# Seven half-block products for all three gates of a gated graph layer

## The diff under test

Each of the two products, weights by h and weights by agg, is halved inside: by feature chunk, by row chunk of the gate weights and by node half. Seven block products cover r, z and n alike, and each is made with h and with agg: 7 x 2 x 3 gates x 3 parts = 126 matmuls of 256 columns per item. The sums of h (`th`) and of agg (`ta`) are separate. The r and z parts share the banks `a_ps`, `b_ps`, `p_ps`; the candidate's h part and agg part lie side by side in `an_ps`, `bn_ps`, `pn_ps`, and the copies and sums between the banks are made for both sets. The weights and their sums are made and split for this layout ahead of each layer.

```diff
--- before.py
+++ after.py
-        hn_ps = [bank(f"hn_ps{j}", [P, N], F32) for j in range(DC)]
-        in0_ps = bank("in0_ps", [P, N], F32)
-        in_ps = [in0_ps[:, :], agg_ps[:, 1, :]]
-
-
-        prod_ps = [t[:, :, :].rearrange("p c t -> p (c t)") for t in (a_ps, b_ps, p_ps)]
-        prod_ps += [t[:, :] for t in (hn_ps[0], hn_ps[1], in0_ps)]
+        an_ps = bank("an_ps", [P, DC, HN], F32)
+        bn_ps = bank("bn_ps", [P, DC, HN], F32)
+        pn_ps = bank("pn_ps", [P, DC, HN], F32)
...
+            def agg_high_first(p, q):
+
+                act.wait_ge(agg_ready, halves(p, q, 0))
+                act.activation(c12_sb[:, :], agg_ps[:, 0, HN:N], ACT.Copy,
+                               scale=AGG_SCALE / H_SCALE).then_inc(c12_ready, 1)
+                act.activation(agg_hi[:, 0, 0:HN], agg_ps[:, 0, 0:HN], ACT.Copy,
+                               scale=AGG_SCALE / H_SCALE).then_inc(agg_hi_ready, 1)
+
...
             def item(p, q, first, last):
                 l, m = q // 2, q % 2
-                agg_high(p, q)
-                act.wait_ge(z1_sig, halves(*before(p, q), DC - 1))
+                ended = before(p, q)
+                act.wait_ge(rz21_ready, items(*ended))
+                r_gate(b_ps, 1, 0)
+                agg_high_first(p, q)
+                act.wait_ge(n21_ready, items(*ended))
+                th24_high(p, q)
+                ta_high(p, q, T1)
+                agg_high_second(p, q)
+                act.wait_ge(pre_ready[1][0], items(*ended))
+                act.wait_ge(pre_ready[1][1], items(*ended))
+                tanh(1)
+                ta_high(p, q, T2)
+                z_gate(b_ps, 1, 0)
+                act.wait_ge(z_sig[1][0], items(*ended))
                 copy_m1(p, q)
-                t_high(p, q, 1)
-                t_high(p, q, 2)
+                copy_m1n(p, q)
                 copy_m5(p, q)
-                state_hi(*before(p, q), first)
-                t_high(p, q, 3)
+                ta_high(p, q, T4)
+                copy_m5n(p, q)
+                ta_high(p, q, T3)
                 if l == LAYERS - 1 and not last:
                     ln_hi(p + 1, m)
+                state_hi(*ended, first)
...
+            def ta_sum(p, q, k, src, scale, other, op):
+
+                dve.scalar_tensor_tensor(out=ta_sb[:, k, :], in0=src, scalar=scale * AGG_SCALE / H_SCALE, in1=other,
+                                         op0=ALU.mult, op1=op).then_inc(ta_ready[k], 1)
+
+            def ta1_sum(p, q):
+
+                dve.wait_ge(c12_ready, items(p, q))
+                dve.wait_ge(agg_hi_ready, halves(p, q, 0))
+                ta_sum(p, q, T1, agg_ps[:, 0, 0:HN], -1.0, c12_sb[:, :], ALU.add)
+
...
             def item(p, q, first, last):
                 l, m = q // 2, q % 2
+                ended, coming = before(p, q), following(p, q)
+                early = first and q < ITEMS - 1
                 ahead = q in (1 if first else 0, 3) and not last
+                offset = q in (2 if first else 1, 4) and not last
                 g = q // 2
-                dve.wait_ge(t_lo_ready, sums(*before(p, q), 3))
-                dve.wait_ge(agg_hi_ready, halves(p, q, DC - 1))
-                t32_sum(p, q)
-                low_aggs(p, q)
-                renew(*before(p, q))
-                t4_sum(p, q)
+                dve.wait_ge(ta_lo_ready[T1], items(*ended))
+                ta1_sum(p, q)
+                dve.wait_ge(n21_ready, items(*ended))
+                gate_n(*ended, 1, 0, bn_ps)
+                pre_n(*ended, 1, 0, bn_ps)
+                low_agg(p, q, 0)
+                dve.wait_ge(ta_lo_ready[T2], items(*ended))
+                ta2_sum(p, q)
+                low_agg(p, q, 1)
+                dve.wait_ge(ta_lo_ready[T4], items(*ended))
+                ta4_sum(p, q)
+                dve.wait_ge(ta_lo_ready[T3], items(*ended))
+                ta3_sum(p, q)
+                weigh(*ended, first)
+                renew(*ended, first)
+                shared_sum(p, q)
+                if q < ITEMS - 1 or not last:
+                    dve.wait_ge(th13_lo_ready, items(p, q))
+                    th13_sum(*coming, early)
+                shared_sum_n(p, q)
+                dve.wait_ge(n11_ready, items(p, q))
+                gate_n(p, q, 0, 0, an_ps)
+                pre_n(p, q, 0, 0, an_ps)
+                if offset:
+                    ln_offset(p + 1, (q - 1) // 3 if not first else (q - 2) // 2)
+                corner_sum(p, q)
+                corner_sum_n(p, q)
+                if q < ITEMS - 1 or not last:
+                    dve.wait_ge(th24_lo_ready, items(p, q))
+                    th2_sum(*coming, early)
+                dve.wait_ge(c22n_ready, items(p, q))
+                gate_n(p, q, 1, 1, c22n_sb)
+                if q < ITEMS - 1 or not last:
+                    th4_sum(*coming, early)
+                if q in (1, 2) and not first:
+                    dve.wait_ge(xo_loaded[q - 1], loads(p - 1))
+                    dve.wait_ge(fin_summed, graphs(p - 1, q - 1))
+                    add_half(q - 1, 0)
+                pre_n(p, q, 1, 1, c22n_sb)
                 if ahead:
                     dve.wait_ge(x_loaded[g], loads(p + 1))
                     ln_statistics(g)
-                if l == LAYERS - 1 and not last:
-                    dve.wait_ge(adj_loaded[m], loads(p + 1))
-                    make_mask(m)
-                if ahead:
                     dve.wait_ge(ln_stats, SC * graphs(p + 1, g))
-                shared_sum(p, q)
+                dve.wait_ge(n12_ready, items(p, q))
+                gate_n(p, q, 0, 1, pn_ps)
+                pre_n(p, q, 0, 1, pn_ps)
                 if ahead:
                     ln_mean_var(g)
                     dve.wait_ge(ln_aggr, SC * graphs(p + 1, g))
                     ln_eps(g)
+                if l == LAYERS - 1 and not last:
+                    dve.wait_ge(adj_loaded[m], loads(p + 1))
+                    make_mask(m)
+                if q in (1, 2) and not first:
+                    add_half(q - 1, 1)
                 if first and q % 2 == 1 and l + 1 < LAYERS:
-                    make_forms(l + 1)
-                if q in (1, 2) and not first:
-                    add_out(p - 1, q - 1)
-                if first and q == 2:
-                    split_layer_lo(2)
-                gates(p, q)
-                if ahead:
-                    ln_offset(p + 1, g)
-                if q < ITEMS - 1 or not last:
-                    dve.wait_ge(t1_lo_ready, items(p, q))
-                    t1_sum(*following(p, q))
-                    weigh(p, q)
-                else:
-                    add_out(p, 0)
...
+            def weigh_block(dst, slots, gates, w_hi, w_lo, x_hi, x_lo, start=False):
+
+                for s, g in zip(slots, gates):
+                    pe.matmul(dst[:, s, :], w_hi[:, g, :], x_hi, start=start and s == slots[0], stop=False,
+                              skip_group_check=True)
+                    pe.matmul(dst[:, s, :], w_hi[:, g, :], x_lo, start=False, stop=False, skip_group_check=True)
+                    last = pe.matmul(dst[:, s, :], w_lo[:, g, :], x_hi, start=False, stop=True, skip_group_check=True)
                 return last
 
...
+                    pe.wait_ge(r_sig[0][0], items(*ended))
+                    pe.wait_ge(z_sig[0][0], items(*ended))
+                    rz(a_ps, wh_hi, wh_lo, A11, *h11, begin=True)
+                    pe.wait_ge(r_sig[0][1], items(*ended))
+                    pe.wait_ge(z_sig[0][1], items(*ended))
+                    pe.wait_ge(th13_lo_ready, items(p, q))
+                    rz(p_ps, wh_hi, wh_lo, S1, *th[T1], begin=True)
+                    pe.wait_ge(pre_ready[0][0], items(*ended))
+                    cand_h(an_ps, A11, *h11, begin=True)
+                    pe.wait_ge(agg_lo_ready, halves(p, q, 0))
+                    rz(a_ps, wxh, wxl, A11, *a11).then_inc(m1_ready, 1)
+                    pe.wait_ge(pre_ready[0][1], items(*ended))
+                    cand_h(pn_ps, S1, *th[T1], begin=True)
+                    pe.wait_ge(ta_lo_ready[T1], items(p, q))
+                    rz(p_ps, wxh, wxl, S1, *ta[T1]).then_inc(m5_ready, 1)
+                    cand_a(an_ps, A11, *a11).then_inc(m1n_ready, 1)
+                    pe.wait_ge(m1_copied, items(p, q))
+                    rz(a_ps, wh_hi, wh_lo, A12, *h21)
+                    cand_a(pn_ps, S1, *ta[T1]).then_inc(m5n_ready, 1)
+                    pe.wait_ge(th24_lo_ready, items(p, q))
+                rz(b_ps, wh_hi, wh_lo, S2, *th[T2])
+                pe.wait_ge(m1n_copied, items(p, q))
+                pe.wait_ge(ta_lo_ready[T2], items(p, q))
+                cand_a(bn_ps, S2, *ta[T2])
+                rz(b_ps, wxh, wxl, S2, *ta[T2]).then_inc(u2_ready, 1)
+                cand_h(bn_ps, S2, *th[T2]).then_inc(u2n_ready, 1)
+                cand_h(an_ps, A12, *h21)
+                pe.wait_ge(agg_lo_ready, halves(p, q, 1))
```

(234 more changed lines are left out.)

597 lines of the change are left out of this document (323 added, 274 removed).

## The program it belongs to

```python
for i in range(3):
    m = jnp.einsum('bnd,de->bne', h, weight[i])
    aggr = jnp.einsum('bst,bsd->btd', A, m)      # A = (adj != 0)
    gi = aggr @ w_ih.T + b_ih                    # split: i_r, i_z, i_n
    gh = h @ w_hh.T + b_hh                       # split: h_r, h_z, h_n
    r = sigmoid(i_r + h_r)
    z = sigmoid(i_z + h_z)
    n = tanh(i_n + r * h_n)
    h = (1 - z) * n + z * h
```

## The kernel as it stood

| | before |
|---|---|
| median of 3 runs | 1754.87 us |
| profiled execution's own time | 1754.06 us |
| its span, first to last instruction | 1752.2 us |
| granted TensorE clock, mean | 0.997 |
| TensorE matmul busy | 1734.8 us (99%) |
| VectorE busy | 1416.5 us (81%) |
| ScalarE busy | 1162.6 us (66%) |
| GpSimd busy | 1066.3 us (61%) |

### Profiler output for the unedited kernel

The page is one execution under the profiler, slowest core; times in us unless marked ns, Lnnn a source line. Parts: engine busy times, 40 slices in busy tenths (PEclk is TensorE's granted clock), DMA queues, the critical chain, the costliest instruction groups (busy, mean ns, idle before and its releaser), DMA issues.

```text
span 1752.2 us, 31907 instructions
## 1 busy us (share of the span) xinstructions
PE 1734.8 (99%) x12007; PEld 1179.9 (67%) x12007; DVE 1416.5 (81%) x1922; ACT 1162.6 (66%) x2012; POOL 1066.3 (61%) x626
## 2 busy tenths in 40 slices
PE   8999999999999999999999999999999999999998
PEld 5667666666666666766666666666676666666665
DVE  6887878788787888888878788787878788788776
ACT  6676666766667676675766667666676666757665
POOL 4667475665656656566474665757566566565644
PEclk9999999999999999999999999999999999999999
DMA  5434243443523333333333343434343343333231
GB/s 156 103 73 109 73 80 102 82 99 79 114 65 87 90 98 96 89 68 104 90 96 86 67 114 76 106 73 89 93 85 97 85 108 72 86 91 74 44 83 48
DMA packets 337851, 154.53 MB, mean 88 GB/s; under 512 B 270672, under 2 KB 321104, under 8 KB 337744
## 3 DMA queue, kind: packets, MB, share of 16 engines
q1 hardware_dynamic: 337744, 152.88, 36.6%
HBM read 69.47 MB, written 16.78 MB: 49 GB/s over the span
## 4 chain that ended last, share of the span: by engine, by line
PE 97%; DVE 1%; DMA 1%; POOL 1%; SPq 0%; issue 0%; ACT 0%; DVEq 0%
PE agg_ps L1076 9%; PE agg_ps L1074 9%; PE b_ps L1049 7%; PE b_ps L1053 7%; PE b_ps L1051 7%; PE p_ps L1049 5%; PE p_ps L1053 5%; PE p_ps L1051 5%; PE a_ps L1049 5%; PE a_ps L1053 5%; PE hn_ps L1032 5%; PE a_ps L1051 5%; PE hn_ps L1033 5%; PE hn_ps L1034 5%; PE in_ps L1032 2%; PE in_ps L1033 2%
## 5 line engine op out<-in xcount | busy, mean ns | idle before, releaser
L441 POOL TENSOR_TENSOR t_lo<-t_sb,t_hi 128x512 f16<-128x512 f32 x288 | 438.8, 1538 | 297.4 <-ACT t_hi L550 297.3
L435 POOL TENSOR_TENSOR t_lo<-t_sb,t_hi 128x512 f16<-128x512 f32 x96 | 153.7, 1601 | 334.5 <-ACT t_hi L545 334.5
L1074 PE MATMUL agg_ps<-mask,nat_hi 128*128 128x512 f16 x768 | 291.2, 379 | 0.0
L1076 PE MATMUL agg_ps<-mask,nat_lo 128*128 128x512 f16 x768 | 291.1, 379 | 0.0
L429 POOL TENSOR_TENSOR hT_lo<-hT,hT_hi 128x1024 f16<-128x1024 f32 x95 | 226.1, 2380 | 15.2 <-ACT hT_hi L540 7.8
L823 DVE TENSOR_TENSOR stage<-b_ps,stage 128x512 f32<-128x512 f32 x96 | 66.3, 691 | 200.7 <-PE b_ps L1053 200.7
L550 ACT ACTIVATE t_hi<-t_sb 128x512 f16<-128x512 f32 x288 | 169.2, 619 | 86.5 <-DVE t_sb L751 86.5
L593 ACT ACTIVATE n_sb<-n_sb,bih_sb,gate_unscale 128x512 f32<-128x512 f32 x192 | 145.8, 806 | 78.9 <-DVE n_sb L776 78.9
L787 DVE TENSOR_TENSOR r_sb<-z_sb,r_sb 128x1024 f32<-128x1024 f32 x95 | 166.4, 1751 | 32.0 <-ACT z_sb L561 31.9
L540 ACT ACTIVATE hT_hi<-hT 128x1024 f16<-128x1024 f32 x95 | 100.4, 1057 | 124.2 <-DVE hT L795 124.2
L795 DVE SCALAR_TENSOR_TENSOR hT<-n_sb,r_sb 128x1024 f32<-128x1024 f32 x95 | 177.1, 1864 | 0.0
(11 more groups left out here) (153 smaller groups left out, 5186.6 us busy)
## 6 DMA issues: line engine op xcount, KB each, us to landing
adj_in<-adj SPq DMA_DIRECT2D x32, 1024.0 KB, 7.6
x_in<-x SPq DMA_DIRECT2D x32, 512.0 KB, 4.0
x_out<-x SPq DMA_DIRECT2D x32, 512.0 KB, 4.9
out<-x_out SPq DMA_DIRECT2D x31, 512.0 KB, 3.1
nat_hi<-hT_hi SPq DMA_TRANSPOSE x64, 3.1
nat_lo<-hT_lo SPq DMA_TRANSPOSE x64, 3.1
stage<-w_t SPq DMA_DIRECT2D x3, 256.0 KB, 5.7
stage<-wih_t SPq DMA_DIRECT2D x2, 384.0 KB, 4.0
```

The lines of the kernel that those rows point to most:

```text
L441: pool.tensor_tensor(t_lo[:, k, :, :], t_sb[:, k, :, :], t_hi[:, k, :, :], ALU.subtract).then_inc(t_lo_ready, 1)
L1074: pe.matmul(agg_ps[:, j, :], nat_hi[m][:, j, c, :], mask[m][:, c, :], start=c == 0, stop=False)
L1076: mm = pe.matmul(agg_ps[:, j, :], nat_lo[m][:, j, c, :], mask[m][:, c, :], start=False, stop=c == SC - 1)
```

## On the chip

Run time went up by 7.0%.

The changed kernel takes 1877.62 us (median of 4 runs, 1875.08 to 1880.44) against 1754.78 us before: a ratio of 1.0701, with a 95% interval of 1.0682 to 1.072. It is slower by 122.8 us. Its profiled execution took 1875.63 us, with a span of 1873.8 us.

The account below looks back on a forecast made before the run. TensorE was taken as the bound: 17.2 us per item, 58 us less over 96 items, 1697 us if never starved. With half the gain kept, about 17.5 us per item, it predicted 1725 us, 8 times in 10 within 1697 to 1768.

Parts of the forecast that it names:

- The work of TensorE: Matmuls per item: 16 aggregation matmuls kept plus 126 short ones, 13.73 + 3.46 = 17.2 us, 0.6 us less than before.
- VectorE's load: VectorE's work per item, about 16.6 of 17.2 us; its order and the renewal might set 18.0 us (slower: 0.25).
- the renewal of the state: New state about 11 us into an item, then high part, low part, transpose: 17.2 to 17.8 us (slower: 0.25).
- The price of an operation of 256 elements: On VectorE, estimated at 0.41 us from 0.681 for 512 elements and 1.224 for 1024.
- the price of the wait for the shared sum: In VectorE's queue: the shared sum, queued behind the renewal, can hold TensorE by some tenths of a microsecond.
- the forecast from TensorE alone: Whole kernel if TensorE is never starved: 0.6 us less per item, 58 us over 96 items, 1697 us.

## Review

### Why the prediction was wrong

It forecast 1725 us, about 30 us faster, and gave a quarter to slower, up to some 1773 us. Point by point:

**The work of TensorE was right.** It counted 126 short and 16 long matmuls per item, 17.2 us. The items that nothing disturbs last 17.21 us, against 17.80 before.

**VectorE's load and the renewal of the state were the wrong rivals.** The prediction expected VectorE, filled to 16.6 of 17.2 us, and the path from the new state through its low part and its transposes to set an item of 17.5 us, or 18.0 at worst. The price of an operation of 256 elements was right (0.41 forecast, 0.415 measured). But the load was priced too high: VectorE worked 15.7 us per item (1002.81 us in 63.7 items), mainly because two operations of the renewal, of 1.75 and 1.86 us on average before, took 1.27 and 1.23. The renewal was priced too long: in the item from 672.64 us the new state was there 9.7 us in, its low part 13.2 us in, and with 3.1 us for the transpose that makes 16.3 us, not 17.2 to 17.8:

```profile
681.13 1.22 DVE L983 SCALAR_TENSOR_TENSOR hT<-n_sb,r_sb 128x1024 f32<-128x1024 f32 x1
683.53 2.27 POOL L476 TENSOR_TENSOR hT_lo<-hT,hT_hi 128x1024 f16<-128x1024 f32 x1 [0.64 <-ACT hT_hi L606]
```

The items of 17.21 us show no wait at all, and TensorE's waits for the transposed state add up to 5.5 us in the whole run. With the sum described next left out, and the rest of that load in place, steady items lasted 17.2 us but for one of 18.25 in a pair.

**The step that failed is the price of the wait for the shared sum.** The prediction said that the shared sum, queued behind the renewal, can hold TensorE by some tenths of a microsecond. It priced VectorE's queue by its length and did not follow what each place in it waits for. The second shared sum held TensorE for 3.0 us, and not because of the renewal. The change puts the first sum of h for the coming item ahead of the second shared sum, which TensorE needs in the current item. When the coming item is of layer 0, that sum of h waits for GpSimd to add up the new state. This is the main cause of the slowdown: in two items of each pair, 30 times in all, TensorE waits 3.0 us (90.1 us in the trace), and these items last 20.3 to 24.4 us in place of 17.2. With GpSimd's sum of the layer-0 state left out from the second pair on, the kernel took 1747.9 us in place of 1877.6: 129.7 us less, more than the whole loss of 122.8. With that sum started earlier on GpSimd it took 1780.7, 97 us less. The kernel before waited for the same sum too, for 6.8 us in all (16 times, 2.1 us at most), but at the end of VectorE's queue, where TensorE lost nothing by it:

```profile
DVE t_sb L742 <- POOL hT L423: 6.8, 16, 2.1
```

**The wait of 3 us comes from two delays.** VectorE stands for 2.10 us; then its sum of h, 512 elements, takes 2.52 us instead of 0.68, because GpSimd has just begun the low part of the state. That is 3.9 us, of which TensorE, with other work for the first 0.9, waits 3.08. With the low part on GpSimd held back until the sum of h was made, that sum took 0.69 us, and the kernel 1786.3 us. The Trainium skill, SBUF — State Buffer, section "Who interferes with whom", says that a VectorE instruction with two SBUF inputs contends with a GpSimd instruction that reads SBUF. The trace agrees: two inputs in SBUF, an end 0.5 us after GpSimd's own. Moving work in either queue meets this again: the last operation of the renewal grew from 1.23 to 3.03 us where the layer-0 sum was moved beside it, and with the sum of h moved behind the corner sums of VectorE the kernel still took 1832.7 us.

**The clock adds to it.** After a wait of 3.08 us the granted clock was 0.50, its lower level, for some 3 us; after eleven of the thirty waits it stayed at 1.00. With the wait filled by 27 unused matmuls the clock stayed at 1.00 and the kernel took 1843.3 us, so the clock cost about 34 us; waits of 1.0 to 1.3 us left it at 1.00. The Trainium skill, TensorE: Matmul & The Clock Gate, Part 1, says that TensorE's activity gate passes half of the clock when the engine is idle and all of it when it is busy, with no setting between; the trace agrees on the two levels (0.50 and 1.00).

**The first pair is a second, smaller loss.** The first six items last 141.3 us against 116.5 before, 24.8 us more; the sixth of them, 21.2 us long, is one of the thirty. In the first item TensorE waits 9.83 us for the first low part of agg. TensorE and VectorE there:

```profile
38.13 0.40 PE L1289 MATMUL a_ps<-agg_hi,wx_hi 128*128 128x256 f16 x1 [9.83 <-DVE agg_lo L945]
```

```profile
32.02 1.38 DVE L901 TENSOR_TENSOR th_sb<-hT 128x512 f32<-128x512 f32 x1 [4.74 <-POOL hT L470]
...
37.66 0.41 DVE L945 SCALAR_TENSOR_TENSOR agg_lo<-agg_ps,agg_hi 128x256 f16<-128x256 f32 x1
```

VectorE again stands, 4.74 us, for a state that GpSimd sums behind weight parts, and the low part (37.66) follows behind it in its queue. The third and the fifth item, the first of layers 1 and 2, wait another 3.9 and 4.0 us for their low part of agg. The run without the later layer-0 sums keeps this loss (141.5 us: its sixth item is 3.3 us shorter, its second 2.6 longer). That the larger set of weight sums causes it was not tried by itself.

**How it adds up.** Without the layer-0 sum the change is 6.7 us faster than before (ratio 0.9962), and the forecast from TensorE alone was 58 us faster. From the spans of that run, the first six items lose 25 us, and the other ninety gain 31.8 us, 0.35 us each, where 0.6 was counted; one item per pair, 1.04 us too long, takes 0.17 of it, by TensorE's waits for low parts of agg and of its sums (0.25 and 0.77 us in one such item). Seven waits for the transposed state, 4.6 us in all, take another 0.05, and the end of the run about 0.02, which leaves next to nothing of the 0.6.

### What to carry to other kernels

An in-order queue is priced by its waits, place by place, not by its busy time: for each operation that another engine needs, ask what stands ahead of it, and what that waits for in every kind of item, the rare ones too. Two items in six paid for a sum that the other four never waited for. And when an operation is moved between VectorE and GpSimd, look at what the other engine does in that moment: VectorE's operations beside one of GpSimd's, both reading the on-chip memory, came out at about two to five and a half times their length here (1.23 us in place of 0.68, 2.33 in place of 0.42).

### What the runs showed of the hardware

- VectorE's sum of 512 elements took 2.52 us beside a GpSimd operation that had begun 0.14 us earlier, and 0.69 us without it; a renewal of 1024 elements took 3.03 against 1.23 us.
- Shortening TensorE's waits from 3.0 to between 1.0 and 1.3 us returned 91 us, of which 90.1 - 34.2 = 56 are the waits themselves; the other 35 are close to the 34 us that the clock cost.
- Not every wait of 3 us was followed by a lower clock: of the thirty stalled items, ten lasted 20.3 us, which is the wait alone (17.21 + 2.9, and 0.2), and one 21.2, with the clock at 1.00; the other nineteen lasted 21.6 to 24.4.
